# A vision-transformer tower: order of copies, exponentials and transposes in the attention loop, and of work in its head

**Profile.** The page is one execution under the profiler, slowest core; times in us unless marked ns, Lnnn a source line. Parts: engine busy times, 40 slices in busy tenths (PEclk is TensorE's granted clock), DMA queues, the critical chain, the costliest instruction groups (busy, mean ns, idle before and its releaser), DMA issues.

```text
span 1630.0 us, 34172 instructions
## 1 busy us (share of the span) xinstructions
PE 1431.7 (88%) x11780; PEld 1315.8 (81%) x11780; DVE 1137.0 (70%) x2700; ACT 467.5 (29%) x1554; POOL 404.6 (25%) x376
## 2 busy tenths in 40 slices
PE   3678888888888878888799999999999999999996
PEld 2567777777777777777689999999999999999994
DVE  4555656666656666565688788887788887788874
ACT  2245545454444544544631100001100000110000
POOL 2434434444444444444320000000000000000000
PEclk9789999999999999999979999999999999999997
DMA  6434444423434442342430000000000000000000
GB/s 210 93 83 107 101 107 98 105 67 89 105 96 111 96 104 63 89 94 56 122 104 27 7 7 0 6 6 6 6 6 4 3 6 6 6 6 6 0 7 13
DMA packets 87959, 90.99 MB, mean 56 GB/s; under 512 B 13248, under 2 KB 82339, under 8 KB 87915
## 3 DMA queue, kind: packets, MB, share of 16 engines
q1 hardware_dynamic: 72779, 70.17, 17.6%
q10 hardware_dynamic: 12544, 12.58, 2.9%
q0 software_dynamic: 2592, 7.65, 1.7%
HBM read 39.99 MB, written 8.43 MB: 30 GB/s over the span
## 4 chain that ended last, share of the span: by engine, by line
PE 75%; ACT 14%; issue 4%; DMA 3%; DVE 2%; POOL 1%; SPq 1%; ACTq 1%; DVEq 0%; POOLq 0%
PE bank L1535 33%; PE bank L1144 12%; PE bank L1580 11%; ACT prob L800 9%; PE bank L1220 4%; PE bank L1204 4%; PE bank L1195 4%; ACT prob_t L808 3%; PE bank L1126 2%; DMA stack<-padded 2%; PE bank L1568 1%; ACT abs_e L781 1%; PE bank L1553 1%; PE bank L464 1%; DMA padded<-gray 1%
## 5 line engine op out<-in xcount | busy, mean ns | idle before, releaser
L1535 PE MATMUL bank<-me,mx_hi 128*128 128x384 f32 x2048 | 532.6, 341 | 0.0
L1535 PEld LDWEIGHTS bank<-me,mx_hi 128*128 128x128 f32 x2048 | 370.4, 188 | 20.8 <-DVE mx_lo L445 0.3
L1418 DVE SCALAR_TENSOR_TENSOR part<-bank,share,part 128x384 f32<-128x384 f32 x448 | 276.1, 617 | 111.1 <-PE bank L1535 97.7
L1535 PE MATMUL bank<-me,mx_lo 128*128 128x384 f32 x1024 | 345.0, 337 | 0.0
L800 ACT ACTIVATE prob<-masked,neg_max 128x128 f32<-128x128 f32 x512 | 199.3, 391 | 285.0 <-PE bank L1204 282.8
L704 POOL TENSOR_TENSOR rotated<-own_part,other_part 128x512 f32<-128x512 f32 x128 | 164.1, 1283 | 378.8 <-DVE other_part L947 361.2
L1461 DVE SCALAR_TENSOR_TENSOR out_part<-bank,share_n,out_part 128x256 f32<-128x256 f32 x448 | 193.8, 478 | 16.3 <-PE bank L1580 11.9
L1535 PEld LDWEIGHTS bank<-me,mx_lo 128*128 128x128 f32 x1024 | 192.5, 188 | 0.0
L1338 POOL TENSOR_TENSOR work<-out_part 128x512 f32<-128x512 f32 x16 | 20.5, 1284 | 593.5 <-DVE out_part L1461 593.5
L1144 PE MATMUL bank<-x_hi,w_hi 128*128 128x256 f32 x512 | 153.7, 300 | 7.3 <-DVE other_part L947 5.8
L1220 PE MATMUL bank<-prob_t,v 128*64 128x128 f32 (+1 forms) x1024 | 76.6, 263 | 91.9 <-ACT prob_t L808 32.8
(11 more groups left out here) (148 smaller groups left out, 2869.7 us busy)
## 6 DMA issues: line engine op xcount, KB each, us to landing
qk<-rotated SPq DMA_DIRECT2D x512, 64.0 KB, 2.1
x_in<-in_x ACTq DMA_DIRECT2D x16, 768.0 KB, 6.9
stack<-padded SPq DMA_DIRECT2D x39, 288.0 KB
v_cross<-v SPq DMA_DIRECT2D x128, 64.0 KB, 2.0
out<-work POOLq DMA_DIRECT2D x16, 256.0 KB, 2.6
work<-in_w_moe SPq DMA_DIRECT2D x9, 384.0 KB, 4.1
padded<-gray SPq DMA_DIRECT2D x13, 258.0 KB, 2.7
qk<-in_w_qkv SPq DMA_DIRECT2D x8, 384.0 KB, 6.6
```

The lines of the kernel that those rows point to most:

```text
L1418: nc.vector.scalar_tensor_tensor(out=(qkv if e == EXPERTS - 1 else part)[:, t, :], in0=src, scalar=by, in1=part[:, t, :], op0=ALU.mult, op ...
L1535: last = nc.tensor.matmul(dst, s[:, ct, t * P:(t + 1) * P], w[:, e, ct, :], start=(n == 0), stop=(n == 3 * CT - 1))
```

**Old kernel.**

- time, median of 3: 1626.22 us (1624.48 to 1635.06)
- the profiled execution, its own time: 1631.65 us
- its span: 1630.0 us
- TensorE busy: 1431.7 us (88%)
- VectorE busy: 1137.0 us (70%)
- ScalarE busy: 467.5 us (29%)
- GpSimd busy: 404.6 us (25%)
- mean granted TensorE clock: 0.976

**Reference program.**

```python
gray = einsum('bchw,c->bhw', x, (0.2989, 0.587, 0.114))[:, None]
edges = conv(gray, scharr, padding='SAME')              # two filters
h = sqrt(square(edges)).sum(axis=1) / 2                 # 16 x 256 x 256

# attention: 16 heads of 64, causal, a query sees keys up to 64 back
xn = rms_norm(layernorm(h))
q, k, v = split(xn @ w_qkv.T, 3)                        # to heads
q, k = rope(q), rope(k)
p = softmax(where(mask, q @ k.T / 8, -1e9))
h = h + (p @ v).reshape(B, T, 1024) @ w_out.T

# 16 experts: gated q, k, v projections of 128, one attention head, expert outputs
h = h + moe_attention(layernorm(h), sim_matrix, gates, q_proj, k_proj, v_proj, o_proj)
```

**Modification.** In ScalarE's loop body the copy of the transposed probabilities (`transposed`) now comes before the exponentials of the next heads (`exponent`), as in the last image's body. TensorE's second transpose of a turn stands in front of the filters and of the layer-norm transposes. GpSimd and VectorE do both rotations of a turn before the divisions and the reciprocals. In the head, the weight chunks are loaded into slots in `masked`, `prob`, `prob_t` and the upper half of `qk` in place of the front of `qk`; all five first chunks are loaded at once; the first image's gray map is stored and loaded by ScalarE's queue with semaphores of its own; the second image's filters come a group later; the work of ScalarE and VectorE is put in another order, and the moves of rotated q and k of groups 0 and 1 no longer wait for all chunks. No computation is added or left out.

```diff
--- before.py
+++ after.py
@@ -220,8 +222,9 @@
         stored = sem("stored")
 
         CHUNKS = CT * GROUPS + PAIRS // 2
-        qk_space = qk[:, :, :, :].rearrange("p a b c -> p (a b c)")
-        raw_slot = [qk_space[:, i * GROUP_COLS:(i + 1) * GROUP_COLS] for i in range(RAW_SLOTS)]
+        raw_slot = [space.rearrange("p a b c -> p (a b c)")[:, 0:GROUP_COLS]
+                    for space in (masked[:, :, :, :], prob[:, :, :, :], prob_t[:, :, :, :],
+                                  qk[:, 4:6, :, :], qk[:, 6:8, :, :])]
 
         def raw_chunk(n):
 
@@ -579,12 +582,12 @@
         def stored_gray(f):
 
             if isinstance(f, int) and f < FIRST:
-                return first_stored, 16 * (f + 1)
+                return (first_stored, 16 * f) if f else (zero_stored, 16)
             return gray_stored, 16 * (f - FIRST + 1)
 
         def loaded_stack(f):
             if isinstance(f, int) and f < FIRST:
-                return first_loaded, 16 * TAPS * (f + 1)
+                return (first_loaded, 16 * TAPS * f) if f else (zero_loaded, 16 * TAPS)
             return stack_loaded, 16 * TAPS * (f - FIRST + 1)
 
         def store_gray(eng, f, stored_sem):
@@ -642,17 +645,17 @@
             load_chunk(0)
             load_chunk(1)
             sp.dma_start(ident[:, :], identity).then_inc(ident_loaded, 16)
-            load_chunk(2)
+            for n in range(2, RAW_SLOTS):
+                load_chunk(n)
             sp.wait_ge(*loaded_stack(0))
-            load_chunk(3)
             sp.dma_start(rope_t[:, 1, :, :], rope).then_inc(rope_loaded, 16)
-            load_chunk(4)
-            sp.dma_start(mask_t[:, :, :], mask).then_inc(mask_loaded, 16)
             for n in range(RAW_SLOTS, CHUNKS):
                 load_chunk(n)
-            sp.wait_ge(w_hi_ready, CHUNKS)
-            sp.wait_ge(w_lo_ready, CHUNKS)
+            sp.dma_start(mask_t[:, :, :], mask).then_inc(mask_loaded, 16)
             for g in range(GROUPS):
+                if g == 2:
+                    sp.wait_ge(w_hi_ready, CHUNKS)
+                    sp.wait_ge(w_lo_ready, CHUNKS)
                 move_rotated(0, g)
                 move_values(0, g)
 
@@ -713,9 +716,6 @@
             pool.wait_ge(borders_zero, 1)
             pool.dma_start(padded[0:1, :], zeros[0:1, :]).then_inc(borders_stored, 16)
             pool.dma_start(padded[ROWS + 1:, :], zeros[0:REACH - STRIP - 1, :]).then_inc(borders_stored, 16)
-            store_gray(pool, 0, first_stored)
-            pool.wait_ge(borders_stored, 32)
-            load_stack(pool, 0, first_loaded)
             add_edges(0)
             inverse_root(0)
             store_gray(pool, 1, first_stored)
@@ -724,10 +724,9 @@
                 rotate(0, g, 0)
                 rotate(0, g, 1)
                 if g == 1:
+                    store_gray(pool, 2, first_stored)
                     add_edges(1)
                     inverse_root(1)
-                if g == 2:
-                    store_gray(pool, 2, first_stored)
                     load_stack(pool, 2, first_loaded)
             normalise(0, 0)
             normalise(0, 1)
@@ -740,6 +739,7 @@
                         inverse_root(n + 2)
                     for which in range(2):
                         rotate(n + 1, g, which)
+                    for which in range(2):
                         normalise(n, 2 * g + 2 + which)
 
             def last_body(n):
@@ -816,29 +816,42 @@
             act.dma_start(x_in[:, :, :, :], x[0].rearrange("c (t p) w -> p c t w", p=P)).then_inc(x_loaded, 16)
             gray_red(0)
 
-            for n in range(CHUNKS):
+            def weights_high(n):
                 act.wait_ge(raw_loaded[n % RAW_SLOTS], 16 * (n // RAW_SLOTS + 1))
                 _, slot, hi, _ = raw_chunk(n)
                 nc.scalar.activation(hi, slot, ACT.Copy).then_inc(w_hi_ready, 1)
-                if n == 2:
-                    act.wait_ge(*loaded_stack(0))
-                    load_image(1)
-                    edge_size(0, (0,))
-                    gray_red(1)
-                    split_x(0)
-                    load_image(2)
-                if n == 3:
-                    act.wait_ge(rope_loaded, 16)
-                    nc.scalar.activation(rope_t[:, 0, :, :], rope_t[:, 1, :, :], ACT.Copy,
-                                         scale=float(HEAD_DIM) ** -0.5).then_inc(rope_scaled, 1)
-                if n == 7:
-                    values(0, 0)
-                    edge_size(1, (0, 1))
-                    gray_red(2)
+
+            weights_high(0)
+            weights_high(1)
+            act.wait_ge(borders_zero, 1)
+            store_gray(act, 0, zero_stored)
+            weights_high(2)
+            act.wait_ge(borders_stored, 32)
+            load_stack(act, 0, zero_loaded)
+            weights_high(3)
+            weights_high(4)
+            act.wait_ge(*loaded_stack(0))
+            load_image(1)
+            edge_size(0, (0,))
+            gray_red(1)
+            split_x(0)
+            load_image(2)
+            act.wait_ge(rope_loaded, 16)
+            nc.scalar.activation(rope_t[:, 0, :, :], rope_t[:, 1, :, :], ACT.Copy,
+                                 scale=float(HEAD_DIM) ** -0.5).then_inc(rope_scaled, 1)
+            for n in range(RAW_SLOTS, CT * GROUPS):
+                weights_high(n)
+            values(0, 0)
+            gray_red(2)
+            weights_high(8)
+            weights_high(9)
             values(0, 1)
+            weights_high(10)
+            weights_high(11)
             values(0, 2)
+            edge_size(1, (0, 1))
+            values(0, 3)
             split_x(1)
-            values(0, 3)
             exponent(0, 0)
             exponent(0, 1)
 
@@ -875,14 +888,14 @@
                     elif not (isinstance(n, int) and n == 0):
                         split_o(n - 1, GROUPS - 1)
                         values(n, GROUPS - 1)
+                    transposed(n, 2 * g)
                     exponent(n, 2 * g + 2)
-                    transposed(n, 2 * g)
-                    exponent(n, 2 * g + 3)
-                    if edges and g == GROUPS - 1:
-                        split_x(n + 2)
                     transposed(n, 2 * g + 1)
                     if edges and g == 0:
                         edge_size(n + 2, (0, 1))
+                    if edges and g == GROUPS - 1:
+                        split_x(n + 2)
+                    exponent(n, 2 * g + 3)
                     if load and g == 1:
                         gray_red(n + 3)
             bodies_a(act, body, last_body)
@@ -1041,38 +1054,41 @@
                 last.then_inc(band_part if dy < TAPS - 1 else band_ready, 1)
             gray_green(0)
             gray_blue(0)
-            for n in range(CHUNKS):
+            def weights_low(n):
                 dve.wait_ge(w_hi_ready, n + 1)
                 _, slot, hi, lo = raw_chunk(n)
                 nc.vector.tensor_tensor(lo, slot, hi.bitcast(F32), ALU.subtract).then_inc(w_lo_ready, 1)
-                if n == 2:
-                    second_edges(0)
-                    layer_stats(0)
-                    layer_moments(0)
-                    layer_norm(0)
-                    gray_green(1)
-                    gray_blue(1)
-                    split_x(0)
-                if n == 4:
-                    dve.wait_ge(rope_scaled, 1)
-                    rotate(0, 0, 0)
-                if n == 5:
-                    rotate(0, 0, 1)
-                if n == 7:
-                    rotate(0, 1, 0)
-                if n == 8:
-                    rotate(0, 1, 1)
-                if n == 9:
-                    layer_stats(1)
-                    layer_moments(1)
-            for g in range(2, GROUPS):
-                rotate(0, g, 0)
-                if g == 2:
-                    layer_norm(1)
-                    gray_green(2)
-                rotate(0, g, 1)
-                if g == 2:
-                    gray_blue(2)
+
+            for n in range(RAW_SLOTS):
+                weights_low(n)
+            second_edges(0)
+            layer_stats(0)
+            layer_moments(0)
+            layer_norm(0)
+            gray_green(1)
+            gray_blue(1)
+            split_x(0)
+            weights_low(5)
+            dve.wait_ge(rope_scaled, 1)
+            rotate(0, 0, 0)
+            rotate(0, 0, 1)
+            weights_low(6)
+            weights_low(7)
+            rotate(0, 1, 0)
+            rotate(0, 1, 1)
+            weights_low(8)
+            gray_green(2)
+            weights_low(9)
+            rotate(0, 2, 0)
+            gray_blue(2)
+            rotate(0, 2, 1)
+            weights_low(10)
+            weights_low(11)
+            layer_stats(1)
+            layer_moments(1)
+            rotate(0, 3, 0)
+            layer_norm(1)
+            rotate(0, 3, 1)
             dve.wait_ge(mask_loaded, 16)
             mask_scores(0, 0)
             row_max(0, 0)
@@ -1094,9 +1110,8 @@
                     if g == 1 and not (isinstance(n, int) and n == 0):
```

(12 more changed lines are left out.)

**Effect.** The edit saved 9.1% of the run time.

The changed kernel takes 1481.27 us (median of 4; 1479.8 to 1483.69) against 1628.03 us for the kernel before (median of 4): a ratio of 0.9095, 95% interval 0.9061 to 0.9129. That is 147 us less, where 112 us were forecast; the time lies 4 us under the forecast range of 1485 to 1556 us.

The account below looks back on a forecast made before the run. The prediction took TensorE to bound both stages, with idle gaps in the attention stage, and the head to be bounded by the first stack's arrival and then gaps. 1626 - 108 (loop) - 4 (head) = 1514 us, range 1485 to 1556 us.

Parts of the forecast that it names:

- The cause: Attention turn: first transpose to value product takes 6.0 us; copies first make it 3.3 to 3.5, against TensorE's own 3.75.
- strongest way to lose: Attention loop: late odd-pair exponentials make the ring through VectorE and GpSimd 48.5 us long, so 1626 us; within 1%: 0.03.
- ScalarE's split of the attention output: Attention loop, ScalarE: the split would be held up by the odd pair's late exponentials; no size of its own.
- The saving in an image: Attention loop: 7.2 us less TensorE idle in each of 15 image bodies, 108 us in all.
- the 1.3 us kept: Attention loop: TensorE gaps expected to remain in each image after the change, 1.3 us.
- fixed at 40 us: Attention loop: an image was 48.5 us, 8.5 of it TensorE idle; VectorE and GpSimd stay below TensorE at 40 us.
- The filters' place: Attention loop, TensorE: the output projection (1.4 us) behind the filters covers ScalarE's two absolute values; likewise the layer-norm transposes.
- The head: Before the loop: bounded by the first stack's arrival at 21.44 us, then gaps before TensorE; 4 us saved.
- The feared delay of the first stack: Head: earlier weight chunks may delay the first stack by 1 to 3 us through shared DMA.
- 108 and 4 us: Forecast savings: 108 us from 15 image bodies of the attention loop, 4 us from the head.

**Why the prediction had the cause and missed the size.**

**The cause holds, but as two parts that need each other.** The prediction said that in each turn TensorE waited because ScalarE put a set of exponentials (1.6 us) in front of each copy of transposed probabilities (0.6 us), so that two such sets lay between the first transpose and the value product. That order is the main cause of the 147 us. With it alone put into the kernel before, the kernel took 1545.0 us (81 us saved); with it alone taken out of the changed kernel, 1598.1 us (117 us lost). In the loop TensorE's idle time fell from 8.54 to 0.76 us an image. In a plain turn the time from the first transpose to the value product fell from 5.8 us (the prediction read 6.0) to 3.7 us, all of it TensorE's own work, which the prediction put at 3.75.

**The prediction gave VectorE's order no part in the sum; that it came true all the same is luck.** It argued that VectorE (124.2 of 200 us busy) stays below TensorE, which is so, and put nothing on the order of its work. But the copy's new place makes the second exponentials of a turn late, and VectorE's reciprocal of their sums waits for them. What stands behind that reciprocal is late with it: in one turn layer norm and a gray step, in the next the low part of x, for which TensorE waits. The changed kernel with only this order put back took 1524.3 us, 43 us more, with a wait of 2.7 us an image; ScalarE's order alone left the same wait. The prediction's strongest way to lose was a ring through VectorE by the late exponentials. It is real in part: VectorE's masks do come late. But ScalarE's split of the attention output, named there too, was not held (it waited 0.17 us, for TensorE), and with the copies' order alone an image takes 42.37 us, not 48.5. The change brings the wait down to 0.8 us by doing that work while the exponentials run. The forecast took the gaps as gone without asking what would keep them away, and only the rest of the change made that come true.

**The saving in an image was sized at 7.2 us and was 9.05 us.** This is the step that failed, a mis-sized term: over 15 images it is 28 of the 35 us by which the forecast fell short. Two parts: 0.76 us of gaps are left, not the 1.3 us kept (0.5 us an image); and TensorE's busy time was taken as fixed at 40 us, but fell from 39.27 to 37.98 us with the same 5150 instructions (1.3 us an image, 19 us over 15 images). A gap costs more than its length. One part is the fill behind it: in the chain, four transposes that followed a short wait took 0.64 us, and 0.44 us where nothing was waited for. The other is the clock. In the kernel before it was at its lower level after 4 of the gaps of about 2 us in these 11 images: a value product and scores behind such a gap took 1.97 and 1.69 us, in place of 1.12 and 1.03 us.

Two runs tell the parts from each other. In the changed kernel with ScalarE's old order an image had 7.39 us of gaps, none over 1.8 us, and a mean granted clock of 1.00, and 38.91 us of busy time: 0.9 us more than in the changed kernel, with nothing lost to the clock. The kernel before has as many gaps an image (seven), so of its 1.3 us an estimated 0.9 are the fill and 0.4 the clock. In the kernel with ScalarE's order alone and in the one with the reciprocal moved ahead, where a gap of 2.7 us stood in each image, it is the other way round: few gaps, but a mean granted clock of 0.97 and 0.96, and busy time of 39.2 and 39.3 us. With the alternating rotations the gap was 1.2 us, the clock 1.00 and busy time 37.98 us.

The Trainium skill (TensorE: Matmul & The Clock Gate, section "The HAM clock gate") says that the clock passes half or all of its pulses by how busy the engine has lately been; the traces agree, with 1.00 (2.4 GHz) ahead of the gaps and 0.50 (1.2 GHz) behind some of them.

**The filters' place was right and small.** With filters and layer-norm transposes back in front of the second transpose the kernel took 1492.2 us, 11 us more: the wait for ScalarE's absolute values (0.5 us) came back and the wait for x's low part grew from 0.8 to 1.1 us. With rotations, reciprocals and divisions alternating as before it took 1487.4 us, 6 us more.

**The head was sized at 4 us and gave 10 us.** With the head alone changed the kernel took 1616.4 us, and the kernel before beside it 1626.4. The feared delay of the first stack by earlier weight chunks did not come (21.44 us before, 21.30 us after). The moves of rotated q and k, which had waited for all weight chunks, began at 42.34 us in place of 60.87 us, and VectorE's first masks at 63.36 in place of 71.92 us. Which part of the head's change brings this was not tried by itself.

Together, in the two profiled executions (spans 1630.0 and 1479.1 us, 150.9 us apart): 8.6 us up to the first masks; 140.6 us from there to the last image's attention output, of which 15 bodies at 9.05 us are 135.8 us and 4.9 us, in the last image and the bodies at the edges, were not taken apart; 1.7 us in the experts. The prediction's 108 and 4 us were each short.

**What to carry to other kernels.**

When one engine stands in two chains, put first what the bound engine waits for, and then look for what the postponed work now holds up on the engines in order behind it: here the place of one reciprocal among VectorE's other work decided over 43 us of 147. Size a removed gap at more than its length: the operations behind it also get their pipelined pace and the full clock back. Measure the period between two markers of the loop, split in busy and idle, before and after; a forecast that holds busy time fixed leaves this part out.

**What the runs showed of the hardware beyond what was expected.**

- VectorE's layer norm and gray steps, which read SBUF alone, were stretched while GpSimd worked, and its operations that read PSUM were not. A gray step (two inputs in SBUF) took 1.52 us from 318.70 us, beside a division on GpSimd from 318.60 us for 1.08 us, and 0.68 us in the kernel before, where it began at 308.81 us and GpSimd's division had ended at 308.75; masks and rotations, with one input in PSUM, took 0.66 to 0.69 us throughout. The Trainium skill (SBUF — State Buffer, section "SBUF: two separate sides") says that a VectorE operation with two SBUF inputs and a GpSimd operation that reads SBUF take a shared port pair as an exclusive lock, held for a whole instruction; these rows agree roughly: the gray step took 0.84 us longer, and 0.98 us of GpSimd's division were left when it began. Where a gray step began first (330.11 us in the changed kernel) it took 0.69 us, and GpSimd's division from 330.25 us took 1.46 us, against 1.04 at the median.
- One operation of the layer norm took 0.40 us at the shortest and up to 1.47 us in the changed kernel. There the pair took 2.5 us, under GpSimd's two rotations now running back to back, where it was 1.45 us before, beside one division. A cost of this is not seen: the exponentials behind began at 334.04 us, 1.3 us after their maxima were out (332.73 us), and VectorE then waited 0.17 us for x's high part. It was not tried.
- The clock fell behind gaps of 2 to 2.7 us, but not behind every one. In the kernel before it fell behind 4 of the 11 gaps of 2.0 us at one place of the image, and behind none of the 11 of about 2.2 us at another. Of the 11 gaps of 2.7 us it fell behind 9 in the kernel with ScalarE's order alone, and behind 7 in the one with the reciprocal moved ahead. What decides which are hit was not tried.
